# Where the fourth expert's second half runs: in the edge attention, or in the last stage

**Trace summary.** How to read it: one execution, slowest core, us unless ns; L and a number is a source line. 1 busy time by engine, 2 the same in 40 slices (tenths; PEclk the granted TensorE clock), 3 DMA queues, 4 the chain that set the end, 5 groups by cost and what they waited for, 6 DMA issues and landing times. The chain is left out here.

```text
span 7341.6 us, 120864 instructions
## 1 busy us (share of the span) xinstructions
PE 5243.0 (71%) x33053; PEld 3843.4 (52%) x33222; DVE 4629.0 (63%) x11648; ACT 1465.6 (20%) x3347; POOL 4238.4 (58%) x5199
## 2 busy tenths in 40 slices
PE   1888869895555555555555457999999999799930
PEld 1777757773444444444444354555555555477730
DVE  2599979995555555555555465565555555577777
ACT  0022224441000000000000012222222222266620
POOL 0045547776777777777777406665555555366630
PEclk9977768886777777777777658999998999899965
DMA  1011113332333333333334882121111114611138
GB/s 46 22 40 43 43 52 115 106 99 77 104 104 104 104 104 104 104 104 104 104 104 98 82 202 61 34 42 32 37 37 32 32 37 37 30 42 42 39 111 321
DMA packets 357322, 575.88 MB, mean 78 GB/s; under 512 B 100363, under 2 KB 260784, under 8 KB 348397
## 3 DMA queue, kind: packets, MB, share of 16 engines
q0 software_dynamic: 153520, 269.47, 18.6%
q1 hardware_dynamic: 138294, 250.49, 10.4%
q10 hardware_dynamic: 65154, 51.35, 2.2%
HBM read 458.15 MB, written 112.87 MB: 78 GB/s over the span
## 5 line engine op out<-in xcount | busy, mean ns | idle before, releaser
L1123 POOL DMA_INDIRECT ns_got<-xs_d,ns_index x1880 | 1796.3, 955 | 602.7 <-issue 546.8
L1146 PE MATMUL ns_part<-ns_got,ns_spread 128*128 128x256 f32 x3760 | 1373.9, 544 | 1058.0 <-DMA ns_got<-xs_d,ns_index 1013.6
L1146 PEld LDWEIGHTS ns_part<-ns_got,ns_spread 128*128 128x128 f32 x3760 | 1048.7, 286 | 1382.9 <-issue 1128.0
L1428 POOL DMA_INDIRECT am_got<-tab_d,am_index x1192 | 1134.2, 952 | 1044.4 <-ACT am_index L1443 710.7
L1168 DVE TENSOR_TENSOR agg<-agg,ns_part 128x256 f32 x1880 | 792.6, 422 | 1111.3 <-PE ns_part L1146 998.9
L1553 DVE TENSOR_REDUCE am_most<-am_spread 128x4 f32<-128x512 f32 x1192 | 805.4, 690 | 810.8 <-PE am_spread L1489 690.1
L1929 PE MATMUL ex_h_ps<-ex_ut,ex_w 128*128 128x256 f32 x2368 | 751.7, 446 | 0.0
L1949 PE MATMUL ex_y_ps<-ex_w,ex_hid 128*128 128x256 f32 x2368 | 678.0, 410 | 0.6 <-ACT ex_hid L1940 0.6
L829 POOL DMA_INDIRECT rec_gnn<-g_grains,g_index x468 | 521.4, 1114 | 201.1 <-issue 141.5
L829 POOL DMA_INDIRECT rec_gat<-g_grains,g_index x288 | 334.3, 1161 | 375.5 <-ACT g_grains L855 296.8
L1929 PEld LDWEIGHTS ex_h_ps<-ex_ut,ex_w 128*128 128x128 f32 x2368 | 448.6, 210 | 193.2 <-issue 149.6
(11 more groups left out here) (331 smaller groups left out, 7581.1 us busy)
## 6 DMA issues: line engine op xcount, KB each, us to landing
co_y<-y_d SPq DMA_DIRECT2D x14, 3584.0 KB, 14.1
g_keys<-bucket_gnn SPq DMA_DIRECT2D x52, 792.0 KB
y_d<-ex_y SPq DMA_DIRECT2D x49, 768.0 KB, 4.2
ns_got<-xs_d,ns_index POOLq DMA_INDIRECT x1880, 2.8
g_keys<-bucket_gat SPq DMA_DIRECT2D x32, 792.0 KB
am_got<-tab_d,am_index POOLq DMA_INDIRECT x1192
x_d<-rt_x ACTq DMA_DIRECT2D x14, 896.0 KB, 6.0
ut_d<-rt_ut ACTq DMA_DIRECT2D x28, 448.0 KB, 3.9
```

The source lines that it names most:

```text
L1123: pool.indirect_dma_start(got[:, slot, g], None, xs_d, bass.IndirectOffsetOnAxis(ap=index[:, slot, g:g + 1], axis=0)).then_inc(gathered[sl ...
L1146: pe.matmul(part[:, g, 0:D], spread[:, slot % 2, g], got[:, slot, g], start=True, stop=True).then_inc(multiplied, 1)
L1428: pool.indirect_dma_start(got[:, slot, g, 0:TABW], None, tab_d, bass.IndirectOffsetOnAxis(ap=index[:, slot, g:g + 1], axis=0)).then_inc(ga ...
```

**Old kernel.**

| what | value |
| --- | --- |
| time, median of 3 runs | 7319.21 us (7316.36 to 7325.84) |
| profiled execution: its time, its span | 7343.4 us, 7341.6 us |
| attention's groups (L1779) | 149, from 6394.2 to 7040.3 us |
| last stage | from 7108 us to the end |
| 6420 to 7020 us: busy us of PE, PEld, DVE, ACT, POOL | 570.16, 470.51, 444.69, 402.88, 393.96 |
| its granted TensorE clock, DMA share, GB/s | 0.99, 0.14, 42 |
| 7108 to 7341.6 us: busy us of PE, DVE, ACT | 0, 161.37, 0 |
| its granted TensorE clock, DMA share, GB/s | 0.50, 0.90, 330 |

**Reference program.**

```python
x = x + _L0_gnn_ref(_layernorm(x), src, dst, edge_weight, deg_isqrt, deg_isqrt)
u = _layernorm(x)                                   # tokens, 12500 x 256
h = (u @ W_gat).reshape(M, HEADS, NUM_EXPERTS)
e = leaky_relu(a_src[src] + a_dst[dst], 0.2)        # per edge and head
alpha = softmax of e over the edges of one dst
agg = segment_sum(h[src] * alpha, dst) + b_gat
scores = layernorm(agg).mean over heads             # 4 scores per node
w = softmax of the best two scores, 0 for the others
for ei in range(4):
    hh = gelu(u @ W1[ei] + b1[ei])                  # 256 -> 512
    out = out + w[ei] * (hh @ W2[ei] + b2[ei])      # 512 -> 256
return x + out
```

**Change tried.** Of the fourth expert's 48 steps, steps 0 to 23 (`EARLY = 24`) stay in the attention, one step to six groups instead of three: two `hide` matmuls in each of four groups, four `mix` matmuls in each of two. Steps 24 to 47 run in `combine`: TensorE, ScalarE and VectorE each get the step's parts, and ScalarE's queue loads its tokens. Their outputs are written to `kept`, a view of `rows` (the gathered rows of the attention, no longer used), and are not stored to `y_d`. From step 6 on `combine` reads three experts' outputs only; the fourth's come from `kept`, to which eight tiles made by earlier stages are loaded once. `res` is a view of `rows` as well. VectorE takes two steps' outputs in each of the first twelve steps of `combine`. All loops of `combine` are unrolled.

```diff
+EARLY = 24
 def attention(...)
-    PARTS_OF_STEP = 3
-    STEPS = experts.STEPS - 1
+    PARTS_OF_STEP = 6
+    STEPS = EARLY
...
-                if part and part[3] == 1:
+                if part and part[3] == 3:
                     experts.activate(act, part[0], 0, weights, 0)
...
-                if part and part[3] < 2:
+                if part and part[3] < 4:
                     if part[3] == 0:
                         experts.tokens_in(pe, part[1], part[2])
-                    for n in range(4 * part[3], 4 * part[3] + 4):
+                    for n in range(2 * part[3], 2 * part[3] + 2):
                         experts.hide(pe, part[0], part[1], weights, 0, n)
                 elif part:
-                    for n in range(8):
+                    for n in range(4 * (part[3] - 4), 4 * (part[3] - 4) + 4):
                         experts.mix(pe, part[0], 0, weights, 0, n)
...
-                if part and part[3] == 2:
+                if part and part[3] == 5:
                     wait(dve, experts.stored[0], 16 * part[0])
                     experts.take(dve, part[0], 0, weights, 0, experts.y[:, 0])
...
+def combine(nc, x1_d, y_d, gate, rows, experts, weights, out):
     steps = NT // TG
+    LATE = range(EARLY, experts.STEPS - 1)
+    FIRST = EARLY * experts.PAIR // TG
+    T0, T1 = EARLY * experts.PAIR, (experts.STEPS - 1) * experts.PAIR
+    E = EXPERTS - 1
+    TAKES = 2
+    room = rows[:].rearrange("p c f -> p (c f)")
+    kept = room[:, 0:(NT - FIRST * TG) * D].rearrange("p (t f) -> p t f", f=D)
+    res = room[:, (NT - FIRST * TG) * D:(NT - FIRST * TG + 2 * TG) * D].rearrange("p (s t f) -> p s t f", s=2, f=D)
-        res = sb("res", [P, 2, TG, D], F32)
...
         def _(sp):
+            for step in range(steps):
+                slot, whole = step % 2, step < FIRST
+                wait(sp, added, PER * (step - 1))
+                width = (EXPERTS if whole else E) * D
+                sp.dma_start(y[:, slot, :, 0:width], node_rows(y_d, step)[:, :, 0:width]).then_inc(loaded[slot], 16)
+                wait(sp, stored[slot], 16 * (step // 2))
+                sp.dma_start(res[:, slot], node_rows(x1_d, step)).then_inc(loaded[slot], 16)
+                if step == 1:
+                    for a, b in ((FIRST * TG, T0), (T1, NT)):
+                        sp.dma_start(kept[:, a - FIRST * TG:b - FIRST * TG],
+                                     y_d[a * P:b * P, E * D:].rearrange("(t p) f -> p t f", p=P)).then_inc(loaded[1], 16)
+
+        @block.tensor
+        def _(pe):
+            def hide(q):
+                experts.tokens_in(pe, q % 2, q // 2)
+                for n in range(8):
+                    experts.hide(pe, q, q % 2, weights, 0, n)
+
+            hide(EARLY)
+            for q in LATE:
+                if q + 1 in LATE:
+                    hide(q + 1)
+                for n in range(8):
+                    experts.mix(pe, q, 0, weights, 0, n)
 
         @block.vector
         def _(dve):
+            for step in range(steps):
+                slot = step % 2
+                wait(dve, added, PER * (step - 1))
+                dve.tensor_copy(g[:, slot], gate[:, step * TG:(step + 1) * TG, :]).then_inc(picked, 1)
+                dve.wait_ge(picked, step + 1)
+                for e in range(EXPERTS):
+                    q = EARLY + TAKES * step + e // TAKES
+                    if e % TAKES == 0 and q in LATE:
+                        at = q * experts.PAIR - FIRST * TG
+                        experts.take(dve, q, 0, weights, 0, kept[:, at:at + experts.PAIR])
+                    dve.wait_ge(loaded[slot], 32 * (step // 2 + 1 + slot))
+                    if e:
+                        dve.wait_ge(added, PER * step + TG * e)
+                    if e == E and step >= FIRST:
+                        last = min((step + 1) * TG, T1) - 1
+                        dve.wait_ge(experts.taken, last // experts.PAIR + 1)
+                    for k in range(TG):
+                        y_e = y[:, slot, k, e * D:(e + 1) * D] if e < E or step < FIRST else kept[:, (step - FIRST) * TG + k]
+                        dve.scalar_tensor_tensor(out=res[:, slot, k], in0=y_e, scalar=g[:, slot, k, e:e + 1],
+                                                 in1=res[:, slot, k], op0=ALU.mult, op1=ALU.add).then_inc(added, 1)
 
         @block.scalar
         def _(act):
...
+            def load(q):
+                act.wait_ge(experts.hidden, (q - 1) * experts.FO)
+                for half in range(2):
+                    act.dma_start(experts.ut[:, q % 2, half],
+                                  experts.ut_d[half][:, q * experts.TOK:(q + 1) * experts.TOK]
+                                  ).then_inc(experts.ut_in[q % 2], 16)
+
+            load(EARLY)
+            load(EARLY + 1)
+            for step in range(steps):
+                for q in range(EARLY + TAKES * step, EARLY + TAKES * (step + 1)):
+                    if q in LATE:
+                        experts.activate(act, q, 0, weights, 0)
+                    if q + 2 in LATE:
+                        load(q + 2)
+                if step:
+                    store(step - 1)
+            store(steps - 1)
```

More of the change, by code:

```diff
@@ L240, in build @@
                       b_gat, ln_gamma, ln_beta, C)
-        combine(nc, x1_d, y_d, nodes["gate"], out)
+            combine(nc, x1_d, y_d, nodes["gate"], rows, experts, last_expert, out)
 def constants(nc, the_chain, pidx, pidx_i, iota_i, iota_f, iota_b, ident, ident_b, later, ones_b, ones_f):
@@ L1963, in store @@
                      y).then_inc(stored, 16)
-def combine(nc, x1_d, y_d, gate, out):
+def combine(nc, x1_d, y_d, gate, rows, experts, weights, out):
     steps = NT // TG
+    LATE = range(EARLY, experts.STEPS - 1)
[3 more added lines that the diff above has]
+    TAKES = 2
+    assert len(LATE) % TAKES == 0 and len(LATE) // TAKES <= steps
+    room = rows[:].rearrange("p c f -> p (c f)")
+    kept = room[:, 0:(NT - FIRST * TG) * D].rearrange("p (t f) -> p t f", f=D)
+    res = room[:, (NT - FIRST * TG) * D:(NT - FIRST * TG + 2 * TG) * D].rearrange("p (s t f) -> p s t f", s=2, f=D)
     with ExitStack() as ctx:
@@ L2008, in _ @@
-            peeled(dve, steps // 2, body)
+            for step in range(steps):
[18 more added lines that the diff above has]
+                                                 in1=res[:, slot, k], op0=ALU.mult, op1=ALU.add).then_inc(added, 1)
@@ L2010, in _, with store @@
         @block.scalar
         def _(act):
-            def store(step, slot):
+            def store(step):
                 act.wait_ge(added, PER * (step + 1))
[L2014 to L2022, removed]
@@ L2023, in _ @@
-            act.dma_start(out[(steps - 1) * TG * P:whole, :].rearrange("(t p) f -> p t f", p=P),
-                          res[:, 1, 0:TG - 1]).then_inc(stored[1], 16)
-            act.dma_start(out[whole:N, :], res[0:LAST, 1, TG - 1]).then_inc(stored[1], 16)
+                slot = step % 2
+                if step < steps - 1:
+                    act.dma_start(node_rows(out, step), res[:, slot]).then_inc(stored[slot], 16)
+                    return
+                whole = N - LAST
+                act.dma_start(out[step * TG * P:whole, :].rearrange("(t p) f -> p t f", p=P),
+                              res[:, slot, 0:TG - 1]).then_inc(stored[slot], 16)
@@ new lines, in store @@
+                act.dma_start(out[whole:N, :], res[0:LAST, slot, TG - 1]).then_inc(stored[slot], 16)
+            def load(q):
[6 more added lines that the diff above has]
+            load(EARLY + 1)
```

**Predicted.** The prediction took TensorE to set the attention's pace, and the store-to-slot-reuse loop to end the last stage's wait. From 7319 us it took 100 for the attention and added 35 for the last stage: 7254 us, range 7200 to 7312.

**Effect.** New time over old: 0.9969, so close to no change.

The change takes the median from 7324.73 us to 7305.10 us (12 runs each), a ratio of 0.9969 with an interval of 0.9956 to 0.9981: faster by some 0.3%, where 7254 us were forecast. It lies inside the stated range of 7200 to 7312 us, near its upper end. The profiled execution has a span of 7292.5 us.

What follows compares the result with a forecast made beforehand.

Steps and rivals of the forecast that it cites:

- TensorE sets the pace of the attention before: Attention of the kernel before: TensorE busy 570 of 600 us, VectorE 445; the expert's two matmul lines take 350 us.
- The attention gains about 100 us, as a group falls from 4.41 to 3.7 us: Attention, 24 of 48 expert steps removed: 144 groups, each 0.71 us shorter, give 102 us, called 100.
- the sum of work and waits: Attention, time per group: 3.24 us plus half of the idle time (0.56), less some overlap, about 3.7 us.
- the floor of 3.24 us: Attention's last groups, without an expert: 3.24 us from one to the next, taken as the least a group can take.
- Half of VectorE's idle time goes, with half of the Gelu visits: Attention: of VectorE's idle 152 us, waiting for ScalarE in Gelu and table loads, half stays, 0.56 us a group.
- The last stage grows by 35 us: Last stage, given 24 expert steps: some 5 us more in each of six pairs of steps, and a later start.
- the loop through store and load: Last stage: from a step's end through its store to its slot's next use; some 5 us more per pair of steps.
- The way to a slower kernel, a clock of 0.50 in the last stage: Last stage: TensorE at 0.50 clock, 24 steps of 15.6 us take 374 us, total 7380 us; slower given 0.10.
- The argument that such a load had 0.99 in the attention: Last stage: TensorE should be busy most of the time, and such a load has clock 0.99 in the attention.

**Why the prediction was wrong.**

**The main cause.** Taking half of the expert's steps out of the attention was priced at TensorE's clock of before, and the clock did not stay. With less work TensorE came to wait for VectorE, which itself waited for ScalarE in its Gelus: 102.9 us in 560, in 87 waits of up to 2.3 us, against 21.1 us in 600 before. Behind many of these waits its records show the lower level (1.2 GHz), eight `mix` records taking 3.44 us instead of 1.97. Over the attention the granted clock fell from 0.99 to 0.90. That it is the clock was shown by adding work: idle matmuls (whose results are overwritten unread) put into these waits held it at 1.00 and shortened the attention from 596.8 to 553.4 us, 43.4 us.

The Trainium skill describes such a thing in "TensorE: Matmul & The Clock Gate", section "A second HAM failure mode: psum-queue depth-cycling": a TensorE that idles briefly and often between groups of matmuls has its clock go up and down, and loses throughput. This case's trace agrees in the clock going up and down, with 1.97 and 3.44 us for the same eight records.

**Point by point.**

- *TensorE sets the pace of the attention before.* Right as far as it went: with Exp for Gelu in all 48 steps of the kernel before, which spares ScalarE its table loads, the attention stayed at 645.5 us (646.1), and ScalarE, freed of the loads, waited 117.6 us for TensorE's `hide`. So, as the kernel ran, taking the table loads away only put a wait for TensorE in their place. But part of the reason was again the clock, 0.91 instead of 0.99: where it stayed at 1.00, three groups went from about 13.1 us to between 12.2 and 12.6, and elsewhere they took 13.5 to 14.1.
- *The attention gains about 100 us, as a group falls from 4.41 to 3.7 us.* This is the step that failed. It measured 4.03 us a group and 49.3 us in all (646.1 to 596.8); with the last stage of before put back the attention took the same 596.7 us. With the clock held by idle matmuls it was 553.4 us, 3.74 us a group and a gain of 92.7 us, so the sum of work and waits was nearly right and the clock was the term left out: 43.4 of the 50.7 us that are missing. A sign of it stood in the rows that the sum used: the last groups, from which the floor of 3.24 us was read, carry no expert and ran at a granted clock of 0.50 in the kernel before.
- *Half of VectorE's idle time goes, with half of the Gelu visits.* Not so as the kernel runs: the wait for ScalarE fell from 152 us in 600 to 119 us in 560. With the clock held it was 70.7 us in 500, or 0.54 us a group, where 0.56 was assumed. The Gelu visit itself is worth 553.4 - 522.6 = 30.8 us with the clock held, and 596.8 - 518.9 = 77.9 us with it free, as the waits that a visit makes are among those behind which the clock falls.
- *The last stage grows by 35 us.* It grew by 20.6 us (233.8 to 254.4), and with the last stage of before put back it took 233.6 us. The mechanism was another one. I expected the loop through store and load to set the pace; VectorE's wait for loads fell from 65.8 to 26.1 us, and it waits 43.7 us for TensorE, whose round of one step is 8.16 us: 3.69 us of `hide`, 3.62 us of `mix` and some 0.85 us of waits for ScalarE between them. 20.4 us of the 43.7 are the first step's start. The takes themselves add 24 x 0.69 = 16.6 us.
- *The way to a slower kernel, a clock of 0.50 in the last stage.* It did not come: the clock there was 0.97 to 1.00 from 7050 to 7250 us. I looked for the clock in the wrong stage. The argument that such a load had 0.99 in the attention was used for the stage that gained work, and its reverse was not asked for the stage that lost it.

The sum: -100 + 35 = -65 us were forecast; the stages show -49.3 + 20.6 = -28.7, the medians -19.6 (7324.73 to 7305.10), the ratio's interval -32 to -14. That 7305 us still lies between 7200 and 7312 is luck in part: the 14 us that the last stage cost less than forecast make up for some of the 51 us that the attention did not give. With the idle matmuls the whole kernel took 7243.78 us, 77 us less than before (7321.01), close to the forecast for a clock that stays.

**Open.** Which waits lower the clock was not found out: in the changed kernel waits of 1.00 and 1.16 us stand ahead of slow records, and one of 2.02 us ahead of fast ones. Another distribution of the expert's parts over the six groups, which might avoid the waits without idle matmuls, was not run, nor was the kernel before with Exp and the clock held. The last stage's round of 8.16 us was read from the trace; no run changed its order. In each of the kernels one to three rounds near group 95 are several us longer (27.2 us for groups 92 to 97 after, against 24.5); a loop of the program turns back there, and whether that is the cause was not tried.

**What to carry to other kernels.**

Before pricing work that is taken off TensorE, ask what TensorE will wait for afterwards, and price the work that remains at both levels of its clock: here the saving was 92.7 us with the clock held and 49.3 us as it ran. Look up the granted clock of every stretch from which a price is read. When a large cut moves the time little, compare the mean duration of the same matmul before and after (395 and 388 ns against 439 and 466) and the granted clock of the stretch; if they moved, idle matmuls in the waits are a cheap test. Compare stages, not totals, when the stages ahead scatter by more than the effect.

**What the runs showed of the hardware.**

- The same records ran at two speeds within ten us of each other: eight `mix` records 1.97 and 3.44 us, eight transposes 0.61 and 1.06 us. The waits ahead of slow records were of 1.0 to 2.0 us only (1.00, 1.16, 1.74 and 2.02 us), and another of 2.02 us was followed by records at full speed.
- Adding matmuls made a kernel faster: 17 of 512 columns to each six groups took 43.4 us from the attention. And taking work off another engine gained nothing: without the 96 table loads of ScalarE the attention of before took 645.5 us instead of 646.1, with the clock at 0.91 instead of 0.99, and ScalarE waited 117.6 us for TensorE.
- A Gelu among other functions costs its table loads: the trace of before has 59.0 us for 46 ahead of the Gelus (`L1940 ACT ACT_TABLE_LOAD x46 | 59.0, 1283 | 0.8`) and nearly as many again (45) ahead of the Exps that follow. The Trainium skill, "ScalarE: Activation LUTs", section "What ACT_TABLE_LOAD costs", states about 1283 ns for the load itself; the trace agrees, with a mean of 1283 ns.
- The stages ahead of the attention, the same in all these kernels, ended between 6357.5 and 6394.2 us in seven profiled executions.
